# Second attention: masks of the row maxima moved to VectorE, scores one head ahead, three waits of the front moved

## The edit

The scores have no mask matmul; instead VectorE's TENSOR_REDUCE becomes a TENSOR_TENSOR_REDUCE that adds a mask from SBUF and takes the minimum of the negated sum, writing the elements to an unused bf16 tile `junk`, for which it waits once a head for its own earlier work. Scores run one head ahead of the transposed scores, and the maxima of a group are shifted by one head accordingly. In the front the copies of V go from ScalarE to VectorE; the transposes of the context, and ScalarE's copy of them, go ahead of the suffix sums; and the waits for the last output copies, V and the maxima's transpose go from the end of the front to the first `sums`.

```diff
--- before.py
+++ after.py
@@ -1532,7 +1532,8 @@
         ones_b = sb("ones_b", [P, P], BF16)
         ones = sb("ones", [P, P])
         after = sb("after", [P, P])
-        mask_s = sb("mask_s", [P, P], BF16)
+        mask_s = sb("mask_s", [P, SEQ])
+        junk = sb("junk", [P, 2, WIDTH], BF16)
         mask_t = sb("mask_t", [P, P], BF16)
         wT = sb("wT", [P, DC, 4 * D])
         bias3 = sb("bias3", [P, D], BF16)
@@ -1690,7 +1691,7 @@
             aff(ident[:, :], ALU.not_equal, 1.0, 0, -1, 1).then_inc(const, 1)
             aff(ident_b[:, :], ALU.not_equal, 1.0, 0, -1, 1).then_inc(const, 1)
             aff(after[:, :], ALU.is_gt, 0.0, 0, -1, 1).then_inc(const, 1)
-            aff(mask_s[:, :], ALU.is_ge, MASKED, 0, -1, 1).then_inc(const, 1)
+            aff(mask_s[:, SEQ - P:], ALU.is_ge, MASKED, 0, -1, 1).then_inc(const, 1)
             aff(mask_t[:, :], ALU.is_ge, MASKED, 0, 1, -1).then_inc(const, 1)
             pool.memset(sel[:, 15:16], 1.0 / SEQ).then_inc(const, 1)
             pool.wait_ge(free_ok, 1)
@@ -1779,10 +1780,9 @@
                     act.wait_ge(qk_ev, 4 * k + 4)
                     wait(act, parts_out, 16 * k)
                     nc.scalar.copy(flat(qp[:, 0, :, :]), flat(qf[:, :, :])).then_inc(qk_hi, 1)
-                    wait(act, va_ok, k)
-                    for i in range(BT):
-                        act.wait_ge(v_ps, BT * k + i + 1)
-                        nc.scalar.copy(vw[:, i, :], p_p[:, i % 2, 0:D]).then_inc(v_ev, 1)
+                if fin:
+                    act.wait_ge(ct_ps, k - 2)
+                    nc.scalar.copy(xT[:, :, :], p_s[:, 0:2, :]).then_inc(ct_ok, 1)
                 if t:
                     wait(act, back_ev, BT * (k - 2))
                     for i in range(BT):
@@ -1790,9 +1790,6 @@
                         nc.scalar.copy(suf[:, i, :, :].rearrange("p h c -> p (h c)"), SUF[i][:, 0:HEADS * VW]).then_inc(suf_ev, 1)
                     act.wait_ge(w_ready, k - 1)
                     nc.scalar.activation(wm[:, :, :], wm[:, :, :], ACT.Exp).then_inc(w_exp, 1)
-                if fin:
-                    act.wait_ge(ct_ps, k - 2)
-                    nc.scalar.copy(xT[:, :, :], p_s[:, 0:2, :]).then_inc(ct_ok, 1)
                 if t:
                     for j in range(HG):
                         group = HG * (k - 2) + j
@@ -1886,6 +1883,11 @@
                 if t:
                     wait(dve, sw_ok, k - 2)
                     V.tensor_tensor(wm[:, :, :], mneg[:, par, :, :], ng[:, bass.ds(k - 2, 1), :].rearrange("p a h -> p h a").to_broadcast([P, HEADS, BT]), ALU.add).then_inc(w_ready, 1)
+                if proj:
+                    wait(dve, va_ok, k)
+                    for i in range(BT):
+                        dve.wait_ge(v_ps, BT * k + i + 1)
+                        V.tensor_copy(vw[:, i, :], p_p[:, i % 2, 0:D]).then_inc(v_ev, 1)
                 if fin:
                     dve.wait_ge(xr_in, 16 * (k - 2))
                     for i in range(BT):
@@ -1898,16 +1900,12 @@
                     dve.wait_ge(pv_ps, HG * (k - 2) + j + 2)
                     V.tensor_copy(flat(oT[:, bass.ds(j, 1), :]), p_p[:, 0, :]).then_inc(ot_ok, 1)
 
-                if s or t:
-                    for j in range(HG - 1):
-                        if s:
-                            for g in range(GH):
-                                maxima(k, par, GH * j + g)
-                        if t:
-                            sums_out(j)
-                if s:
-                    for g in range(GH):
-                        maxima(k, par, GH * (HG - 1) + g)
+                for j in range(HG):
+                    if s:
+                        for h in range(GH * j + min(j, 1), min(GH * j + GH + 1, HEADS)):
+                            maxima(k, par, h)
+                    if t and j < HG - 1:
+                        sums_out(j)
                 if s:
                     dve.wait_ge(smax, H3 * k + 3)
                     wait(dve, mt_ps, k - 1)
@@ -1929,7 +1927,13 @@
 
                 first = 3 * (HEADS * (k - 1) + h)
                 to = lambda i: mneg[:, 1 - par, bass.ds(h, 1), i]
-                red = lambda i, src: V.tensor_reduce(to(i), src, AX.X, ALU.max, negate=True)
+                spot = {3: 0, 2: 512, 0: 896, 1: 1024}
+
+                def red(i, src):
+                    n = (i + 1) * P
+                    return V.tensor_tensor_reduce(junk[:, h % 2, spot[i]:spot[i] + n], src, mask_s[:, SEQ - n:], -1.0, -MASKED, ALU.add, ALU.min, to(i))
+
+                wait(dve, smax, first)
                 dve.wait_ge(s_ps, first + 1)
                 red(3, p_s[:, 0, :]).then_inc(smax, 1)
                 dve.wait_ge(s_ps, first + 2)
@@ -2030,6 +2034,15 @@
                         for c in range(DC):
                             last = mm(p_p[:, i % 2, 0:D], xT[:, c, i * P:(i + 1) * P], wT[:, c, 2 * D:3 * D], start=c == 0, stop=c == DC - 1)
                         last.then_inc(v_ps, 1)
+                if fin:
+                    pe.wait_ge(ctx_ok, k - 2)
+                    if proj:
+                        pe.wait_ge(qk_ev, 4 * k + 4)
+                    pe.wait_ge(back_ev, BT * (k - 2))
+                    for c in range(DC):
+                        for i in range(BT):
+                            last = tr(p_s[:, c, i * P:(i + 1) * P], cx[:, i, c * P:(c + 1) * P], ident[:, :])
+                    last.then_inc(ct_ps, 1)
                 if t:
                     pe.wait_ge(vs_ok, k - 1)
                     for i in range(BT):
@@ -2045,17 +2058,10 @@
                             last = mm(dst, ones[:, :], behind, start=False, stop=True)
                         last.then_inc(suf_ps, 1)
                 if fin:
-                    pe.wait_ge(ctx_ok, k - 2)
                     if proj:
-                        pe.wait_ge(qk_ev, 4 * k + 4)
                         pe.wait_ge(v_ev, BT * k + BT)
                     elif t:
                         pe.wait_ge(mt_ok, k - 1)
-                    pe.wait_ge(back_ev, BT * (k - 2))
-                    for c in range(DC):
-                        for i in range(BT):
-                            last = tr(p_s[:, c, i * P:(i + 1) * P], cx[:, i, c * P:(c + 1) * P], ident[:, :])
-                    last.then_inc(ct_ps, 1)
                     pe.wait_ge(ct_ok, k - 2)
                     for i in range(BT):
                         if i >= 2:
@@ -2072,24 +2078,21 @@
                     pe.wait_ge(ones_in, 32)
                     pe.wait_ge(m_in, 48 * (k - 1))
                     wait(pe, suf_ev, BT * (k - 1))
-                    wait(pe, o_ev, BT * (k - 2))
                     if proj:
                         pe.wait_ge(qk_ev, 4 * k + 4)
-                        pe.wait_ge(v_ev, BT * k + BT)
-                    else:
-                        pe.wait_ge(mt_ok, k - 1)
                 elif s:
                     pe.wait_ge(qk_ev, 4 * k + 4)
                 if not (s or t):
                     return
                 pe.sem_inc(heads_on, 1)
+                if s:
+                    scores(k, par, 0)
                 for j in range(HG):
-
-                    for g in range(GH):
+                    for h in range(GH * j, GH * j + GH):
                         if t:
-                            weights(k, par, GH * j + g)
-                        if s:
-                            scores(k, par, GH * j + g)
+                            weights(k, par, h)
+                        if s and h + 1 < HEADS:
+                            scores(k, par, h + 1)
                     if t:
                         sums(k, par, j)
 
@@ -2102,8 +2105,7 @@
                     pe.wait_ge(smax, n + m + 1)
                     for i, lo in blocks:
                         hi = lo + (i + 1) * P
-                        mm(p_s[:, m, lo:hi], query(i), keys(i), start=True, stop=False, skip_group_check=True)
-                        last = mm(p_s[:, m, hi - P:hi], ident_b[:, :], mask_s[:, :], start=False, stop=True, skip_group_check=True)
+                        last = mm(p_s[:, m, lo:hi], query(i), keys(i), start=True, stop=True, skip_group_check=True)
                     last.then_inc(s_ps, 1)
 
             def weights(k, par, h):
@@ -2121,6 +2123,10 @@
             def sums(k, par, j):
 
                 group = HG * (k - 2) + j
+                if j == 0:
+                    wait(pe, o_ev, BT * (k - 2))
+                    pe.wait_ge(v_ev, BT * min(k + 1, BATCH))
+                    pe.wait_ge(mt_ok, k - 1)
                 pe.wait_ge(vg_ok, group + 1)
                 pe.wait_ge(ot_ok, group + 1)
                 pe.wait_ge(exp_ev, 2 * GH * group + 2 * GH + 2)
```

## What the kernel has to compute

```python
Q = (x @ wq.T + bq).reshape(b, l, h, hd).transpose(0, 2, 1, 3)   # K and V likewise
scores = jnp.einsum('bhqd,bhkd->bhqk', Q, K) / scale
causal = jnp.triu(jnp.ones((l, l), bool), 1)
scores = jnp.where(causal[None, None], jnp.asarray(-1000000000.0, x.dtype), scores)
...
scores = scores * head_gates[:, :, None, None]
attn = jax.nn.softmax(scores, axis=-1)
out = jnp.einsum('bhqk,bhkd->bhqd', attn, V)
return out.transpose(0, 2, 1, 3).reshape(b, l, d) @ wo.T + bo
```

## Baseline

| | |
|---|---|
| median of 3 runs | 2879.46 us (2874.92 to 2888.62) |
| profiled execution | 2879.93 us, span 2878.2 us |
| PE busy over the span | 2494.9 us, 87% |
| DVE busy | 1517.1 us, 53% |
| ACT busy | 935.9 us, 33% |
| POOL busy | 860.0 us, 30% |
| maxima of attention b (L1932) on DVE | 416.6 us busy, x1024 |
| mask matmuls of the scores (L2106) on PE | 192.8 us busy, x1024 |

### One profiled run, no edit

How to read it: one execution, slowest core, us unless ns; L and a number is a source line. 1 busy time by engine, 2 the same in 40 slices (tenths; PEclk the granted TensorE clock), 3 DMA queues, 4 the chain that set the end, 5 groups by cost and what they waited for, 6 DMA issues and landing times. The chain is left out here.

```text
span 2878.2 us, 38268 instructions
## 1 busy us (share of the span) xinstructions
PE 2494.9 (87%) x14146; PEld 1572.8 (55%) x14146; DVE 1517.1 (53%) x3750; ACT 935.9 (33%) x1614; POOL 860.0 (30%) x781
## 2 busy tenths in 40 slices
PE   6888888749999996659999999999988685999998
PEld 3344444435666664325666666666655483666665
DVE  5999998942222223645666665666655262222221
ACT  4555555421101010104444444444444370101010
POOL 2556665551111111133322323322320053111111
PEclk9999998869999998859999999999999657999999
DMA  8000000013332323195556575656560462232321
GB/s 260 15 23 30 34 34 28 32 66 121 107 116 103 118 103 110 61 147 82 103 105 107 98 110 102 115 96 108 99 103 31 135 246 86 99 119 99 115 95 51
DMA packets 224166, 274.23 MB, mean 95 GB/s; under 512 B 20679, under 2 KB 203717, under 8 KB 224018
## 3 DMA queue, kind: packets, MB, share of 16 engines
q1 hardware_dynamic: 206790, 236.21, 34.4%
q0 software_dynamic: 12592, 33.26, 3.2%
q10 hardware_dynamic: 4636, 2.79, 0.3%
HBM read 180.04 MB, written 92.67 MB: 95 GB/s over the span
## 5 line engine op out<-in xcount | busy, mean ns | idle before, releaser
L1932 DVE TENSOR_REDUCE b_mneg<-b_p_s 128x1 f32<-128x512 f32 (+3 forms) x1024 | 416.6, 482 | 34.1 <-PE b_p_s L2106 34.1
L1804 ACT ACTIVATE b_pt<-b_p_t 128x512 f32<-128x512 f32 (+1 forms) x512 | 339.9, 703 | 287.0 <-PE b_p_t L2118 287.0
L2105 PE MATMUL b_p_s<-b_ks,b_qs 96*128 96x512 bf16 (+3 forms) x1024 | 241.6, 311 | 22.6 <-DMA b_ks<-parts 20.9
L2117 PE MATMUL b_p_t<-b_qs,b_ks 99*128 99x512 bf16 (+3 forms) x1024 | 232.1, 301 | 21.6 <-DVE b_xr L1894 13.7
L1000 PE MATMUL m_p_h<-m_xeT,m_w 128*128 128x512 f32 x512 | 224.5, 597 | 4.7 <-DMA m_w<-in_L_ffn_w 4.7
L1009 PE MATMUL m_p_y<-m_w,m_hT 128*128 128x256 f32 x1024 | 225.0, 380 | 1.6 <-issue 0.8
L1451 PE MATMUL n_p_y<-n_w,n_hT 128*128 128x256 f32 x1024 | 225.0, 380 | 1.6 <-issue 0.8
L1442 PE MATMUL n_p_h<-n_xeT,n_w 128*128 128x512 f32 x512 | 224.1, 596 | 0.9 <-DVE n_xeT L1336 0.9
L1009 PEld LDWEIGHTS m_p_y<-m_w,m_hT 128*128 128x128 f32 x1024 | 193.2, 190 | 30.9 <-issue 5.3
L1451 PEld LDWEIGHTS n_p_y<-n_w,n_hT 128*128 128x128 f32 x1024 | 193.2, 190 | 30.9 <-issue 5.3
L2106 PE MATMUL b_p_s<-b_mask_s,b_ident_b 128*128 128x128 bf16 x1024 | 192.8, 225 | 0.0
(11 more groups left out here) (387 smaller groups left out, 4519.8 us busy)
## 6 DMA issues: line engine op xcount, KB each, us to landing
m_w<-in_L_ffn_w SPq DMA_DIRECT2D x32, 1024.0 KB, 8.5
n_w<-in_L_ffn_w SPq DMA_DIRECT2D x32, 1024.0 KB, 8.4
parts<-b_qp SPq DMA_DIRECT2D x16, 1536.0 KB, 6.0
b_qs<-parts SPq DMA_DIRECT2D x192, 128.0 KB, 4.6
b_ks<-parts SPq DMA_DIRECT2D x192, 128.0 KB, 7.4
rows<-a_zero SPq DMA_DIRECT2D x16, 520.0 KB, 11.5
m_xe<-rows SPq DMA_DIRECT2D x16, 520.0 KB, 3.5
n_xe<-rows SPq DMA_DIRECT2D x16, 520.0 KB, 3.6
```

Source lines behind the costliest of these rows:

```text
L1804: nc.scalar.activation(pt[:, g, lo:hi], p_t[:, :, :].rearrange("p a n -> p (a n)")[:, lo:hi], ACT.Exp).then_inc(exp_ev, 1)
L1932: red = lambda i, src: V.tensor_reduce(to(i), src, AX.X, ALU.max, negate=True)
L2105: mm(p_s[:, m, lo:hi], query(i), keys(i), start=True, stop=False, skip_group_check=True)
L2117: mm(p_t[:, bank, lo:lo + SEQ - j * P], key(j), queries(j), start=True, stop=False, skip_group_check=True)
```

## Expected

It took VectorE to bound the second attention's heads; +3.2 - 2.4 = +0.8 us in some 14 steps, plus 2 us in the step without Exps, gave 2893 us, put at 2896 for a visible accumulator read, range 2855 to 2955.

## On the chip

The edit cost 1.7% of the run time.

The changed kernel took 2927.5 us (median of 4, 2924.67 to 2942.41), beside 2882.6 us (median of 4) for the kernel before: a ratio of 1.0168, 95% interval 1.0123 to 1.0212. It is slower by 45 us. The span of the profiled execution is 2928.6 us (2878.2 before).

What follows compares the result with a forecast made beforehand.

Steps and rivals of the forecast that it cites:

- VectorE sets the pace of the heads, and taking matmuls from TensorE gains nothing there: Second attention's heads: bound by VectorE; taking four mask matmuls of 128 columns a head off TensorE shortens only the restart.
- The 0.1 us a group by which VectorE's restart was to shorten: Between groups of four heads: fewer TensorE matmuls shorten only VectorE's restart, by about 0.1 us a group.
- The reduce with a mask has the rate of the plain one: Maxima on VectorE: a similar instruction took 0.34 us for 256 elements, the maxima's pitch is 0.41 us for 320; same rate.
- Its wait drains VectorE, 0.12 to 0.2 us a head: Maxima on VectorE: the new wait at each head drains the engine, estimated at 2 to 3 us a step.
- The first group has five heads ahead of its sums, the last sums an uncovered Exp: 1 us or so: Ends of the head loop: five heads before the first sums, an Exp no longer hidden before the last; another 1 us or so.
- The front gives back 2.4 us a step: Front: V's matmuls waited 1.32 us for ScalarE, the transposed context 1.1 us for its copy; 2.4 us a step gained.
- a wait of 0.9 us: End of the front: its last wait, 0.9 us, goes too, but in full steps VectorE still has to normalise first.
- If the drain costs next to nothing, the front's gain stands alone, 2862 us: Strongest way to the other side: drain nearly free, restarts shorter, about 2862 us; faster by over 0.5% given 0.23.

## Afterwards

### Why the direction came out right and the size too small

The prediction said 2896 us (2855 to 2955), slower. It was slower, but 2927.5 us: by 45 us where 13 to 17 were forecast. Its ground, that VectorE sets the pace, held. Two of its terms failed, and the slow clock was in none of them. The direction was luck: the term that made its sum come out slower, 2 to 3 us a step for VectorE's new wait, measured 0.6 us. With 0.6 in its place, and the rest as forecast, the sum would have been over 1 us a step faster than before.

**The main cause.** Times in a step are counted here from the start of GpSimd's chain, three subtractions of 4.07 us each. The earlier front ran VectorE's normalise of the next sequence (four TENSOR_SCALARs from SBUF to SBUF) into those subtractions. VectorE stood still, and TensorE with it, until GpSimd was done, and TensorE's granted clock then fell. In the trace of the changed kernel the four TENSOR_SCALARs of normalise, which need 1.4 us, take 4.57 us and end only after GpSimd's last TENSOR_TENSOR. TensorE waits 4.29 us for the first maxima. It then works at 0.50 of its clock for 6 us, where the kernel before had 1.00. Moving normalise alone behind the first group of heads took the changed kernel from 2927.5 to 2838.9 us and its step from 64.86 to 58.36 us. Leaving normalise in place and cutting one of GpSimd's three subtractions to a sixteenth gave 2868.3 us, with normalise at 1.37 us.

**"VectorE sets the pace of the heads, and taking matmuls from TensorE gains nothing there": right.** A group in the middle of a step takes 9.11 us after and 9.06 before. The new front without the lookahead gave steps of 63.1 us with the masks on VectorE and of 63.0 us with the masks on TensorE. The 0.1 us a group by which VectorE's restart was to shorten did come: its two waits between groups fell from 1.41 + 0.46 to 1.25 + 0.51 us. The maxima themselves took 0.16 us a group more and used it up.

**"The reduce with a mask has the rate of the plain one": right. "Its wait drains VectorE, 0.12 to 0.2 us a head": too large by three to five times.** Four heads take 6.66 us against 6.50, 0.04 us a head for the heavier instruction and its wait together. In the step that only takes maxima, where the granted clock was 0.50 in both kernels, a head takes 1.64 us against 1.67. The prediction gave no working for its estimate. Of the 2 to 3 us a step that it put into the sum, 0.6 us was there.

**"The first group has five heads ahead of its sums, the last sums an uncovered Exp: 1 us or so": right in kind, too small.** The fifth head is 1.65 us. The uncovered Exp shows as a wait of 0.99 us, but the last group is no longer than before (7.91 us in both kernels from its first maxima to the copy of its sums), since it has one head of maxima less. Without the lookahead the changed kernel took 2902.8 us. With normalise out of the way, the kernel took 2828.1 us without it and 2838.9 us with it. Without it the first sums are copied 0.86 us earlier, the fifth head less the 0.77 us by which the lookahead lets the first maxima start earlier; by the end of the step 0.73 us of that is left.

**"The front gives back 2.4 us a step": this step failed.** The front itself does get shorter: VectorE is ready to normalise at 9.0 us behind the start of GpSimd's chain instead of 12.0. But the maxima begin at 13.51 us instead of 13.78. Of 3.0 us, 0.27 us arrive. The changed kernel's own last step, which has no normalise, shows what the front is worth unblocked: its maxima begin at 9.01 us where the same step of the kernel before has 13.78, and its clock stays at 1.00. The prediction named the normalise that VectorE "still has to" do and for its sake left a wait of 0.9 us out of the gain, but did not ask what GpSimd does at the new place, and left the clock behind a pause unpriced. The kernel before with the changes of the front alone took 2910.3 us, slower than before by 1.0%.

What the Trainium skill says bears this out. Its page "SBUF — State Buffer", section "Who interferes with whom", has VectorE and GpSimd share one pair of SBUF ports as an exclusive lock: whoever issues first holds it for the whole instruction, and a tensor_scalar, where its operands allow a mode that uses both of VectorE's pairs, is among the operations that can take it. The trace agrees: the first TENSOR_SCALAR lasted 3.5 us, to GpSimd's end. That it is this lock and not another is the page's word; the runs show that GpSimd's instruction is what ends the wait.

**What the sum lacked: the clock.** The pause costs twice. In the changed kernel the time from the first maxima to the copy of the first sums is 11.56 us; five heads at the full clock take 9.54 (normalise moved), so the low clock costs 2.0 us a step. With extra matmuls in the pause, steps of one run in which the clock stayed at 1.00 had the copy at 23.07 us, and those in which it fell 24.1 to 25.3.

**The sum as measured.** Start of the maxima -0.27, fifth head +1.65, clock +2.0, the other groups +0.17: +3.55 us in each of twelve steps, 42.5 us, where +0.8 was forecast. The step without an output lost 9.2 us more: there normalise comes right behind the copies of V, and its four TENSOR_SCALARs meet all three subtractions. They took 11.89 us in all. The four in that step (shortest, median and longest in ns):

```profile
L1924 DVE TENSOR_SCALAR b_stg<-b_xb,b_mean,b_rstd x4: 508/3699/4219, 1309.7 to 1321.1; 128x256 f32<-128x256 f32 x4
```

The same happened in the first step, but the second gave that back, since it waits for its input by DMA anyway. Together this is some 51 us by the step times, beside a span longer by 50.4 us and a median longer by 45 us.

**"If the drain costs next to nothing, the front's gain stands alone, 2862 us": wrong as stated.** The drain cost 0.04 us a head or less and the kernel was slower all the same. The front's gain shows only once normalise is moved, and is then larger: the maxima start 4.8 us earlier than before, and the kernel took 2838.9 us.

### What to carry to other kernels

When a change makes one engine reach an instruction earlier, look up what the other engines do at the new time, not what the instruction took at the old one. A short operation from SBUF to SBUF on VectorE beside a long one on GpSimd can cost the rest of the long one, and it belongs where VectorE waits anyway. A lookahead by one unit does not shorten a loop whose slowest engine is already fed; it moves one unit ahead of the first exchange, and pays there. And when TensorE is made to pause, price the slow clock behind the pause as well as the pause.

### What was not expected of the hardware

- VectorE got one instruction in between two of GpSimd's that stood 0.08 us apart, and no more. Four TENSOR_SCALARs that need 1.4 us took 11.89 us beside three subtractions of 4.07 us, at a median of 3.7 us each.
- The masked reduce reads its mask from SBUF and writes SBUF, and was not held up by GpSimd: beside a TENSOR_TENSOR of 2.36 us on GpSimd its 256 elements took 0.42 us, as elsewhere.
- With the filler the granted clock of TensorE fell behind like places in two of the three steps shown and held in the third (by the steps' lengths, in 8 and 4 of 12), with the same instructions and a pause of 1.2 us in all. What separates them no run here shows.
